# A Mamba-2 and ternary feed-forward kernel on eight cores: the row of steps by TensorE, all sums of weight blocks on VectorE

**Profiler page.** One profiled execution on the slowest core, in us unless ns is written; L12 is line 12 of the kernel. 1 busy time (PEld: TensorE's weight loads), 2 busy tenths in 40 slices (PEclk: granted clock), 3 DMA queues, 4 the chain that ended last, 5 costly groups with the idle time before them and its releaser, 6 DMA issues.

```text
span 2437.4 us, 36936 instructions; the slowest of 8 cores (2419.4 to 2437.4 us)
## 1 busy us (share of the span) xinstructions
PE 2283.7 (94%) x12576; PEld 1084.3 (44%) x12576; DVE 1546.2 (63%) x2204; ACT 1143.8 (47%) x1540; POOL 437.7 (18%) x461
## 2 busy tenths in 40 slices
PE   3999999999999999991599999999999999999998
PEld 1454545555555544440244444444444444444443
DVE  1656668988999843381379999999999950101104
ACT  1445458988898830022334444444444434232220
POOL 1000000000000010000034444444444421000000
PEclk9999999999999999995799999999999999999999
DMA  9734568888888797469965555555556569756557
GB/s 151 117 55 66 80 111 170 167 167 164 169 162 161 167 190 157 78 48 77 83 96 87 87 87 87 87 96 106 110 100 114 99 133 199 152 87 136 115 96 256
DMA packets 99464, 296.91 MB, mean 122 GB/s; under 512 B 12496, under 2 KB 20944, under 8 KB 97232
## 3 DMA queue, kind: packets, MB, share of 16 engines
q0 software_dynamic: 51024, 177.56, 46.0%
q1 hardware_dynamic: 48256, 117.00, 21.8%
HBM read 439.15 MB, written 32.90 MB: 194 GB/s over the span
## 4 chain that ended last, share of the span: by engine, by line
PE 74%; DVE 10%; issue 5%; ACT 5%; DMA 3%; another core or an unknown queue 3%; DVEq 0%; POOL 0%; ACTq 0%; SPq 0%; POOLq 0%
PE pb L683 27%; PE pb L713 18%; PE pb L328 17%; PE pb L579 8%; DVE AR L729 4%; DMA XT<-x_prev 1%; PE pb L448 1%; DVE AR L1078 1%; DVE AR L862 1%; ACT AR L1184 1%; PE pb L371 1%; ACT AR L1183 1%; DVE AR L1079 1%; DMA deq_dram<-lst 1%
## 5 line engine op out<-in xcount | busy, mean ns | idle before, releaser
L683 PE MATMUL pb<-AR 128*128 128x512 bf16 x3360 | 731.7, 380 | 11.0 <-DVE AR L1079 11.0
L683 PEld LDWEIGHTS pb<-AR 128*128 128x128 bf16 x3360 | 326.9, 98 | 415.8 <-issue 27.3
L328 PE MATMUL pb<-AR 128*128 128x512 bf16 x2048 | 459.0, 380 | 0.0
L729 DVE SCALAR_TENSOR_TENSOR AR<-AR,convw_sb 128x1024 f32<-128x1024 bf16 x192 | 246.6, 1284 | 105.0 <-ACT AR L1184 90.9
L1520 POOL TENSOR_TENSOR AR<-AR 128x2048 bf16<-128x2048 bf16 x60 | 244.1, 4069 | 327.0 <-ACT AR L1391 171.9
L328 PEld LDWEIGHTS pb<-AR 128*128 128x128 bf16 x2048 | 195.7, 98 | 220.9 <-issue 2.2
L1380 ACT ACTIVATE AR<-AR 128x2048 bf16<-128x2048 bf16 x64 | 121.9, 1910 | 258.7 <-DMA AR<-wd 258.7
L328 PE MATMUL pb<-XT,AR 128*128 128x512 bf16 x1024 | 228.2, 381 | 0.0
L579 PE MATMUL pb<-AR,XT 128*128 128x512 bf16 x1024 | 224.0, 381 | 0.0
L713 PE MATMUL pb<-AR,XT 128*128 128x512 bf16 x1024 | 221.8, 379 | 0.3 <-ACT AR L1380 0.3
L713 PE MATMUL pb<-AR 128*128 128x512 bf16 x1024 | 221.7, 379 | 0.0
(11 more groups left out here) (180 smaller groups left out, 2408.1 us busy)
## 6 DMA issues: line engine op xcount, KB each, us to landing
AR<-whs POOLq DMA_DIRECT2D x64, 512.0 KB, 7.4
AR<-ab_dram SPq DMA_DIRECT2D x64, 512.0 KB, 6.4
AR<-wd POOLq DMA_DIRECT2D x64, 512.0 KB, 13.0
AR<-wg POOLq DMA_DIRECT2D x63, 512.0 KB, 8.7
AR<-wu POOLq DMA_DIRECT2D x63, 512.0 KB, 8.8
AR<-wgt POOLq DMA_DIRECT2D x32, 512.0 KB, 6.3
AR<-ea_dram SPq DMA_DIRECT2D x64, 256.0 KB, 7.1
AR<-wop POOLq DMA_DIRECT2D x32, 512.0 KB, 7.4
```

The lines of the kernel that those rows point to most:

```text
L328: mm = t.matmul(pb[bank][:, :], w[:, kc * 128:(kc + 1) * 128], x[:, kc * T + half * 512: kc * T + (half + 1) * 512], start=(kc == 0), stop ...
L683: mm = t.matmul(bank_of(s, i)[:, :], w[:, kc * 128:(kc + 1) * 128], x[:, kc * 512:(kc + 1) * 512], start=(kc == 0), stop=(kc == 7))
L729: v.scalar_tensor_tensor(u[:], h[:, k:k + T], convw[:, oc * 4 + k: oc * 4 + k + 1], u[:], ALU.mult, ALU.add).then_inc(tap.h, tap.up((key, k)))
```

**Starting point.**

| what | value |
|---|---|
| median of 3 runs | 2443.23 us (2441.43 to 2448.87) |
| the profiled execution's own time | 2439.15 us |
| its span on the slowest core | 2437.4 us |
| spans of the eight cores | 2419.4 to 2437.4 us, mean granted clock 0.979 to 0.983 |
| PE busy | 2283.7 us (94%) |
| DVE busy | 1546.2 us (63%) |
| ACT busy | 1143.8 us (47%) |
| POOL busy | 437.7 us (18%), of it L1520 (GpSimd's sums) 244.1 us in 60 instructions |
| L683, PE, the products | 731.7 us in 3360 matmuls; 11.0 us idle before them, ended by DVE L1079 |
| loads of wg and wu | 512 KB each, 8.7 and 8.8 us from issue to landing (median) |

**Task.**

```python
x = _layernorm(x + _L0_attn_ref(x, ...))     # Mamba-2 block; its last matmul is y @ out_proj_w.T
x = _layernorm(x + _L0_ffn_ref(x, W_g, W_u, W_d))

def _L0_ffn_ref(x, W_g, W_u, W_d):           # x: 2048 wide, W_g and W_u: 8192 x 2048
    def rms_norm(x, eps=1e-8):
        return (x - mean(x)) / sqrt(var(x) + eps)
    def activation_quant(x):                 # per token
        s = 127.0 / max(abs(x))
        return clip(round(s * x), -128, 127) / s
    def ternary_matmul(x, w):
        return matmul(x, sign(w).T)
    xq = activation_quant(rms_norm(x))
    p = silu(ternary_matmul(xq, W_g)) * ternary_matmul(xq, W_u)
    return ternary_matmul(p, W_d)
```

**Patch.** The steps no longer pass through DRAM. For each token tile VectorE multiplies the 128x128 identity by the column of steps into `deq_dg`, four tiles side by side. Four float32 matmuls of 128 columns with a square of ones (`pe_steps`) spread a half of 512 steps over the partitions, and ScalarE copies the result to `deq_row` (`act_steps`). The first half is made behind the fourth transposed tile, ahead of the last quarter of the output projection's last tile; the second behind gate and up block m = 4. VectorE waits at tile 4 for the first four matmuls before it writes `deq_dg` again. The eight stores and two loads of `deq_dram` are gone. GpSimd's `pool_wsum` is gone too, and its sum is the fourth instruction of `dve_wsum`; GpSimd only issues DMA in this part.

```diff
@@ -90,7 +90,6 @@
     ab_dram = nc.dram_tensor("ab_dram", [NH, T], F32, kind="Internal").ap()
     ea_dram = nc.dram_tensor("ea_dram", [NH, T], BF16, kind="Internal").ap()
     r1_dram = nc.dram_tensor("r1_dram", [NTT, 128, HID], F32, kind="Internal").ap()
-    deq_dram = nc.dram_tensor("deq_dram", [2, 4, 128], F32, kind="Internal").ap()
     p_dram = nc.dram_tensor("p_dram", [14, 128, 2 * T], BF16, kind="Internal").ap()
     z_dram = nc.dram_tensor("z_dram", [NTT, 128, 1536], F32, kind="Internal").ap()
 
@@ -171,6 +170,7 @@
     wgb = [AR5[:, i * 4096: i * 4096 + 2048] for i in range(3)] + [XT[:, 24576:26624]]
     wub = [AR5[:, i * 4096 + 2048: (i + 1) * 4096] for i in range(3)] + [XT[:, 26624:28672]]
     deq_row = cv(AR5, 24576, T, F32)
+    deq_dg = cv(AR6, 12288, 512, F32)
     gdb = [cv(AR2, 24576 + i * 2048, 512, F32) for i in range(2)]
     sgev = [cv(AR2, 28672 + i * 1024, 512, BF16) for i in range(4)]
 
@@ -291,13 +291,13 @@
                                           sig("xq_ready"), sig("xqT_filled"), sig("xqT_ready"))
 
     r1_st = [sig(f"r1_{i}_stored") for i in range(2)]
-    deq_st, deq_ld = ([sig(f"deq{i}_{w}") for i in range(2)] for w in ("stored", "landed"))
+    dgq, bcf, dqr = sig("step_on_diagonal"), sig("steps_spread"), sig("step_row_ready")
     wg_ld = [sig(f"wg{i}_landed") for i in range(4)]
     wu_ld = [sig(f"wu{i}_landed") for i in range(4)]
     sgn, guf, slu, pml = sig("gu_signed"), sig("gate_up_filled"), sig("silu_ready"), sig("p_ready")
     gdr, asm = sig("gate_dequantized"), sig("x_sums_ready")
     rw_ld = [sig(f"raw{i}_landed") for i in range(3)]
-    rsg, bsd, bsp = sig("raw_signed"), sig("w_sums_dve_ready"), sig("w_sums_pool_ready")
+    rsg, bsd, bsx = sig("raw_signed"), sig("w_sums_ready"), sig("w_cross_sums_ready")
     mfd, cpd, adv = sig("product_filled"), sig("product_copied"), sig("sums_added")
     gdq, slp, ppr = sig("gate_pair_dequantized"), sig("silu_pair_ready"), sig("p_pair_ready")
     p_st, p_ld = ([sig(f"p{i}_{w}") for i in range(2)] for w in ("stored", "landed"))
@@ -603,6 +603,14 @@
         for tt in range(4):
             pe_op_unit(t, n, tt)
 
+    def pe_steps(t, h, bank):
+
+        for c in range(4):
+            t.wait_ge(dgq.h, dgq.at(4 * h + c))
+            mm = t.matmul(pb[bank][:, c * 128:(c + 1) * 128], ones_sq[:], deq_dg[:, c * 128:(c + 1) * 128],
+                          start=(c == 0), stop=(c == 3))
+        mm.then_inc(bcf.h, bcf.up(h))
+
     def pe_op_quad(t, tt, n0):
         for n in range(n0, n0 + 4):
             pe_op_unit(t, n, tt)
@@ -631,6 +639,8 @@
         pe_op_quad(t, 5, 28)
         pe_op_quad(t, 6, 28)
         pe_xq(t, 3)
+        t.wait_ge(xqe.h, xqe.at((2, 1)))
+        pe_steps(t, 0, 1)
         pe_op_quad(t, 7, 28)
 
     def pe_gate_up(t, m):
@@ -642,12 +652,16 @@
         if m < 3:
             t.wait_ge(ope.h, ope.at((3, UB[m])))
             t.wait_ge(xqe.h, xqe.at((3, 1)))
+            if m == 1:
+                t.wait_ge(dqr.h, dqr.at(0))
         elif m < 6:
             t.wait_ge(pml.h, pml.at(m - 3))
         elif m > 6:
             t.wait_ge(pml.h, pml.at(m - 4))
-        if m in (4, 6):
+        if m == 4:
             t.wait_ge(xqe.h, xqe.at((7, 1)))
+        elif m == 6:
+            t.wait_ge(dqr.h, dqr.at(1))
         for kc in range(NKC):
             t.matmul(gb[:, :], wg3[:, kc, :], xqT[jg][:, kc, :], start=(kc == 0), stop=(kc == NKC - 1))
             mm = t.matmul(ub[:, :], wu3[:, kc, :], xqT[jg][:, kc, :], start=(kc == 0), stop=(kc == NKC - 1))
@@ -671,7 +685,7 @@
                 t.wait_ge(rsg.h, rsg.at(s))
                 t.wait_ge(bsd.h, bsd.at(s))
             elif i == 5:
-                t.wait_ge(bsp.h, bsp.at(s))
+                t.wait_ge(bsx.h, bsx.at(s))
             if s == 0 and i in (1, 2, 4, 5, 6):
                 t.wait_ge(asm.h, asm.at({1: "21+22", 2: "11+12", 4: "11+22", 5: "12-22", 6: "21-11"}[i]))
             seq = 7 * s + i
@@ -688,7 +702,9 @@
         for m in range(4):
             pe_gate_up(t, m)
             pe_xq(t, 4 + m)
-        for m in range(4, 8):
+        pe_gate_up(t, 4)
+        pe_steps(t, 1, 2)
+        for m in range(5, 8):
             pe_gate_up(t, m)
         for s in range(NS):
             pe_products(t, s)
@@ -998,6 +1014,11 @@
                                ALU.mult).then_inc(ln_v.h, ln_v.up((tt, "deq")))
         v.wait_ge(ln_v.h, ln_v.at((tt, "ramax")))
         v.tensor_scalar(col(18), col(18), 127.0, None, ALU.mult).then_inc(ln_v.h, ln_v.up((tt, "sfac")))
+        v.wait_ge(ln_v.h, ln_v.at((tt, "deq")))
+        if tt == 4:
+            v.wait_ge(bcf.h, bcf.at(0))
+        v.tensor_scalar(deq_dg[:, tt % 4 * 128:(tt % 4 + 1) * 128], ident[:], col(19), None,
+                        ALU.mult).then_inc(dgq.h, dgq.up(tt))
 
     def dve_q1(v, tt):
         c = tt * 20
@@ -1039,7 +1060,7 @@
 
         hc, jg = SEQ[m]
         v.wait_ge(guf.h, guf.at(m))
-        v.wait_ge(deq_ld[jg].h, deq_ld[jg].at(0))
+        v.wait_ge(dqr.h, dqr.at(jg))
         if m == 0:
             v.wait_ge(r1_st[0].h, r1_st[0].at(3))
         elif m > 1:
@@ -1077,6 +1098,7 @@
         v.tensor_sub(b[:, 0:1024], r[1][:, 0:1024], r[1][:, 1024:2048])
         v.tensor_sub(b[:, 1024:2048], r[0][:, 1024:2048], r[0][:, 0:1024])
         v.tensor_add(b[:, 2048:3072], r[0][:, 0:1024], r[1][:, 1024:2048]).then_inc(bsd.h, bsd.up(s))
+        v.tensor_add(b[:, 3072:5120], r[0][:], r[1][:]).then_inc(bsx.h, bsx.up(s))
 
     def dve_adds(v, s, which):
         a4 = acc[s % 2].rearrange("p (n h t) -> p n h t", n=2, h=2)
@@ -1344,6 +1366,10 @@
             s.copy(xqT[tt // 4][:, h * 8:(h + 1) * 8, tt % 4 * 128:(tt % 4 + 1) * 128],
                    ptb[banks[h]].rearrange("p (q c) -> p q c", q=8)).then_inc(xqe.h, xqe.up((tt, h)))
 
+    def act_steps(s, h, bank):
+        s.wait_ge(bcf.h, bcf.at(h))
+        s.copy(deq_row[:, h * 512:(h + 1) * 512], pb[bank][:, :]).then_inc(dqr.h, dqr.up(h))
+
     def act_outproj(s):
         act_sign_gu(s, 0)
         for tt in range(4):
@@ -1354,6 +1380,7 @@
         act_xq(s, 2)
         act_sign_gu(s, 1)
         act_xq(s, 3)
+        act_steps(s, 0, 1)
         act_r1(s, 5)
         act_sign_gu(s, 2)
         act_xq(s, 4)
@@ -1367,6 +1394,7 @@
         act_silu(s, 2)
         act_xq(s, 7)
         act_silu(s, 3)
+        act_steps(s, 1, 2)
 
     def act_sign_gu(s, hc):
         i = hc
@@ -1510,16 +1538,6 @@
         for j in range(2):
             g.dma_start(out=raw[s % 3][j][:], in_=w[hc + j]).then_inc(rw_ld[s % 3].h, rw_ld[s % 3].up(s, 16))
 
-    def pool_wsum(g, s):
-
-        g.wait_ge(rsg.h, rsg.at(s))
-        if s < 2:
-            g.wait_ge(r1_st[1].h, r1_st[1].at(NTT - 1))
-        else:
-            g.wait_ge(mfd.h, mfd.at((s - 2, 6)))
-        g.tensor_tensor(bsum[s % 2][:, 3072:5120], raw[s % 3][0][:], raw[s % 3][1][:],
-                        ALU.add).then_inc(bsp.h, bsp.up(s))
-
     def pool_ffn(g):
         g.wait_ge(opu.h, opu.at(25))
         pool_gu(g, 1)
@@ -1530,18 +1548,15 @@
         for i in range(3):
             g.wait_ge(guf.h, guf.at(4 + i))
             pool_raw(g, i)
-        pool_wsum(g, 0)
         for s in range(NS):
-            if s + 1 < NS:
-                pool_wsum(g, s + 1)
             if s + 3 < NS:
                 g.wait_ge(mfd.h, mfd.at((s, 2)))
-                g.wait_ge(bsp.h, bsp.at(s))
+                g.wait_ge(bsx.h, bsx.at(s))
                 pool_raw(g, s + 3)
         for n in range(64):
             if n in (0, 2):
                 g.wait_ge(mfd.h, mfd.at((NS - 3 + n // 2, 2)))
-                g.wait_ge(bsp.h, bsp.at(NS - 3 + n // 2))
+                g.wait_ge(bsx.h, bsx.at(NS - 3 + n // 2))
             elif n == 4:
                 g.wait_ge(mfd.h, mfd.at((NS - 1, 6)))
             elif n >= 12:
@@ -1629,17 +1644,7 @@
         for tt in range(NTT):
             sp_x(q, 1, tt)
         for tt in range(NTT):
-            q.wait_ge(ln_v.h, ln_v.at((tt, "deq")))
-            q.dma_start(out=deq_dram[tt // 4, tt % 4], in_=lst[:, tt * 20 + 19: tt * 20 + 20]
-                        ).then_inc(deq_st[tt // 4].h, deq_st[tt // 4].up(tt, 16))
             sp_r1(q, tt)
-            if tt % 4 == 3:
-                h = tt // 4
-                q.wait_ge(deq_st[h].h, deq_st[h].at(tt))
-                q.wait_ge(xqf.h, xqf.at((3, 1)))
-                q.dma_start(out=deq_row[:, h * 512:(h + 1) * 512],
-                            in_=deq_dram[h].rearrange("c p -> (c p)").partition_broadcast(128)
-                            ).then_inc(deq_ld[h].h, deq_ld[h].up(0, 16))
         for k in range(16, 30):
             q.wait_ge(ppr.h, ppr.at(k))
             q.dma_start(out=p_dram[k - 16], in_=p_pair(k)).then_inc(p_st[k % 2].h, p_st[k % 2].up(k, 16))
```

**Outcome.** The edit saved 3.7% of the run time.

The change made the kernel faster: ratio to the kernel before 0.9626, 95% interval 0.9597 to 0.9656. From 2444.57 us (median, before) that is 2353 us; the profiled execution of the kernel after took 2355.28 us, with a span of 2353.7 us on its slowest core.

A forecast was written before the change was run, and what follows sets the result against it. The prediction took DMA queues to bound the kernel from about 1090 to 1220 us, and GpSimd's sum to hold VectorE up in the products. Terms 65 + 2.5 + 12 = 79.5 us, 77 kept, gave 2366 us, range 2344 to 2394.

The forecast's parts named there:

- The step that failed in part: Step columns' stores, about 1090 to 1220 us: small packets take 2.2 us each; seven stores claim up to 126 us of all engines.
- The sum's first term: Gate and up blocks: weights land soon after issue, first gate block near 1112, fifth near 1150 us; 65 us less.
- ScalarE's own order: Gate and up blocks: once weights land early, ScalarE's order of work limits the starts, fifth block near 1150 us.
- The second term: Step row's second half no longer waits until 1229.8 us; products start 2.5 us sooner, 1 us of step matmuls already paid.
- The third term: Products: VectorE takes two sums per pair but loses GpSimd stalls; TensorE's waits go, 29 pairs x 0.42 = 12 us.
- a wait with its drain: Products: TensorE's wait of 0.25 us per pair of steps, 0.42 us with its drain, expected to go.
- The strongest way to slower: Queues stay slow without small packets and VectorE, with 60 more 1.2 us sums, becomes the limit: 2473 us; slower 0.02.

**Why the prediction was right, and the mechanism that it had only in part.**

The whole change measured a ratio of 0.9626 to the kernel before (2444.6 us), which is 2353 us; predicted were 2366 us, within 2344 to 2394, from a sum of 65 + 2.5 + 12 = 79.5 us, of which 77 were kept.

**The main cause.** The kernel before stored, for each of eight token tiles, a column of 128 steps of 4 bytes to adjacent addresses in DRAM. These 4 KB held the DMA engines up just when the gate and up weights were due. In one of its stretches, from 1104 to 1139 us, the DMA moved 65 GB/s with SyncE's queue at 70.9% of the engines' time, and a weight block landed 86.9 us after its issue; with the stores gone the same stretch moved 167 GB/s, and the block landed after 9.8 us. Shown by taking and giving: the row of steps made by TensorE, with GpSimd's sums kept, took 2364 us against 2426 us of the kernel before beside it, 62 us less; the whole change with only the eight stores added again, which nothing read and no engine waited for before the kernel's end, took 2416.9 us, against 2350.2 us with the same number of 4-byte stores placed 64 or 512 bytes apart. That is 67 us for eight small stores, and the start of the fifth gate block moved by the same 67 us (1210.1 against 1143.4 us). These are the slowest cores; between the medians of the eight cores' spans it is 60 us.

**The step that failed in part: why the stores are slow.** The prediction took 2.2 us for a packet, from a store that took 18.1 us with 8 packets on each of 16 engines, and laid it to small packets as such. The reason was wrong: with the values 64 or 512 bytes apart a store landed in 3.6 or 3.0 us, and cost nothing in the time. It is small writes to adjacent addresses that are slow. Nor does the time stand with the small packets. In the packet records of the kernel before, from 1060 to 1230 us, SyncE's packets of 4 bytes took 9 ns in the median, and the 8 KB packets of its 1 MB stores, behind them on the same queue, 1.75 us on average. With adjacent 4-byte stores added to the kernel after, these took 1.50 us, and in every kernel without such stores, those with values apart included, 0.32 us. What the prediction had about right is the sum: the packets of the 1 MB stores and of the weights took some 1790 us of engine time more than at the mean lengths of the kernel after, which is an estimate of 112 us of all 16 engines, where the prediction had up to 126 for seven stores. That adjacent writes wait for one another, because several of them fall into one unit of memory, and hold up the writes behind them, is the reading that fits, and the unit would be 64 bytes or less; distances under 64 bytes, and how such writes are ordered inside, were not tried. The Trainium skill, "DMA: Bandwidth & Descriptors", Specifications, says that below 512 bytes a DMA engine does a read-modify-write and misses line rate. By that alone the stores 512 bytes apart should have been slow as well; here only adjacent values were, and the measurement decides.

**The sum's first term, 65 us, measured 67.0 us.** By the starts of TensorE's gate blocks, the first came at 1111.0 us instead of 1153.1 and the fifth at 1148.5 instead of 1215.5. The forecast was 1112 and 1150. Both starts were met; what sets them was met in part. The prediction had ScalarE's own order as the limit. That holds for the first block, which waited for ScalarE's two signs and one evacuation in a row (1105.28 to 1110.8 us). From the first block to the fifth TensorE itself was busy for 33.2 of 37.5 us, and waited 2.6 us for VectorE's quantized tile and 1.7 us for ScalarE. Little of the gain came through the clock: in the kernel before TensorE was granted 1.2 GHz, the lower of its two levels, at the end of the 49.7 us in which it stood idle (0.50 of full from 1139 to 1153 us); the first 14 matmuls behind it began 0.43 us apart (the first gap 0.38), and 4 more did after a pause of 24.8 us; at 2.4 GHz, the upper level, they begin 0.22 us apart. After the change 9 did, behind the wait of 2.6 us. What such gaps have above 0.22 us adds up to 3.6 us before and 1.7 us after, so the clock gave back about 2 us.

**The second term, 2.5 us, measured 2.7 us** from the fifth gate block to the first product on the two slowest cores (31.2 to 28.5 us), step matmuls included. The match is in part luck: on three other cores of the kernel before this stretch took 28.4 to 28.7 us already, with the row still loaded from DRAM. TensorE's four float32 matmuls for half a row took 1.13 us and, the second time, 1.05 us, as the 1 us taken for them. VectorE waited 3.25 us at tile 4 for the first of them, and no engine is seen to wait for VectorE then.

**The third term, 12 us, measured 13.9 us on the slowest cores, and 12 to 14 us by core** (737.3 to 739.2 us before, 725.2 us after). With GpSimd's sum running, VectorE's multiply of 128x2048 from SBUF took 5.12 us: it began 2.97 us before GpSimd's instruction ended and needed 2.15 us more. Without it the same multiply takes 2.29 us. So VectorE gained nearly 5 us per pair of steps (2.83 on this multiply, 1.98 on the other two-input sum of 128x2048) and paid 2.4 us for two sums, and its next weight sums were ready before TensorE wanted them: TensorE's idle time before the products went from 11.0 us to 0.0. Some 1.7 us of the 13.9 are the clock again: on that core eight of the products' matmuls began 0.43 us apart (granted clock 0.97 from 1240 to 1300 us), after the change none. The rest is 29 gaps between matmuls, one per pair of steps, of 0.63 us instead of 0.22: 0.42 us each, as the prediction took for a wait with its drain. With the sums alone moved, the kernel took 0.9937 of the kernel before (0.9909 to 0.9965), 15 us. Additions with an input in PSUM took 0.68 us beside GpSimd's sum as well as without. The Trainium skill, "SBUF — State Buffer", Who interferes with whom, has the rule: VectorE and GpSimd take one port pair by an exclusive lock, whoever issues second blocks until the other's instruction ends, and a VectorE `tensor_tensor` with both inputs in SBUF meets GpSimd's reads there. The trace agrees: GpSimd's sum began 1.09 us before the multiply, and the multiply needed 2.15 us after the sum's end, close to the 2.29 us that it takes alone.

**The strongest way to slower did not happen.** It had the queues staying slow and VectorE, with 60 sums more, becoming the limit, at a price of 30 us that no row gives. After the change the queues weren't slow, VectorE stood waiting for 71.5 us in the 500 us from 1300 us on, before the additions that take in ScalarE's copies (69.5 us of it ended by ScalarE), and TensorE never waited for it in the products.

**What the sum left out.** The three terms measured 83.6 us in the two profiled executions, whose times differ by 83.9 us (2439.15 and 2355.28 us). The medians show 91 us in the job of the result and, with all of the change and harmless stores, 76 us in that of the experiments (2426 to 2350 us). The kernel after, with or without the harmless stores, took nearly the same in both; the kernel before did not. The traces place the spread where the DMA was held up: in the three kernels with adjacent 4-byte stores the first gate block began between 1121.8 and 1153.3 us, by core, and in the five without them between 1101.1 and 1111.0 us. Why it differs from job to job is open. So a gain of this kind is known to some 10 us only. The two halves, -62 and -15 us, add up to about the same -76 us.

**What to carry to other kernels.**

A column of one value per partition, stored to adjacent addresses, is a bad transpose: few bytes, but it holds up the DMA engines that everything else needs, and the trace shows that on the packets behind it and not on its own. Look for stretches where the DMA is busy and GB/s are low, and make such a row on TensorE (a diagonal times ones) or keep its values 64 bytes apart. A GpSimd instruction that takes 4.06 us for what VectorE does in 1.22 us, and stops VectorE's two-input work meanwhile, doesn't relieve VectorE: compare its length with the stalls it makes, not with VectorE's busy share, which stood at 63% before and after.

**What was not expected of the hardware.**

- Eight stores of 128 values of 4 bytes cost 67 us at 4 bytes' distance and nothing at 64: one such store took about 18 us until its landing was seen before, and landed in 3.6 us when spread. The prediction made no difference between adjacent and spread addresses.
- The 4-byte packets are recorded with 9 ns each even where they are adjacent; the 8 KB packets behind them took 1.50 to 1.75 us on average instead of 0.32 us.
- The kernel before differed by 18 us between jobs (2444.6 and 2426 us), the one after by 3 us (2353 and 2350.2 us, the latter with harmless stores added).
